# Top-2 experts of a decoder layer: from all experts on all tokens to rows sorted by expert

### What does this kernel compute?

```python
probs = jax.nn.softmax(xf @ w_router, axis=-1)                 # xf: 2048 x 128, 8 experts
top_vals, top_idx = jax.lax.top_k(probs, 2)
gates = top_vals / jnp.sum(top_vals, axis=-1, keepdims=True)
cw = jnp.einsum('tk,tke->te', gates, jax.nn.one_hot(top_idx, 8))
h1 = jnp.einsum('td,edh->eth', xf, w1)                         # hidden width 256
h3 = jnp.einsum('td,edh->eth', xf, w3)
y = jnp.einsum('eth,ehd->etd', jax.nn.silu(h1) * h3, w2)
out = jnp.einsum('etd,te->td', y, cw)
out = out + jax.nn.silu(xf @ sw1) * (xf @ sw3) @ sw2           # shared expert
```

### Which lines change?

Only the shared expert stays dense (four steps). For the rest, each group is routed as soon as its layer norm is transposed: VectorE ranks the eight probabilities, TensorE counts with products of ones and of a triangle which row of its expert's section of a DRAM tensor a token gets, and GpSimd scatters the normalised rows (128 features, then their destination and their gate: 520 bytes) there, 32 scatters of 128 rows. A plan of 39 tiles of 128 rows, each of one expert, is made by VectorE. The sync engine reads tile numbers into a register and loads each tile back; TensorE transposes it, ScalarE copies the tile's w1 and w3 out of the weights of all experts, which stay resident, at an address from a register, TensorE reads w2 at such an address, and GpSimd scatters 39 results by token. The two results of a token are then read back and added, group by group, ahead of the next layer norm. Products with the experts are plain fp32 in place of three fp32r products.

```diff
+RW = D + 2
+ROWS = E * N + 7 * P
...
+        x_areas = (R[:, 0, :, :].rearrange("p s n -> p (s n)"), G[:, 4, 1, :], G[:, 2, 0, :])
+        row_at = lambda i: x_areas[i // 15][:, i % 15 * RW:(i % 15 + 1) * RW]
+        y1_at = lambda i: (G[:, 5, i // 16, i % 16 * D:(i % 16 + 1) * D] if i < 32 else xnT[:, (i - 28) * D:(i - 27) * D])
...
-            for k in range(E + 1):
-                if k >= 2:
-                    sp.wait_ge(S["down0"], NG * (k - 1))
-                s = "w_e0b" if k % 2 else "w_e0a"
-                if k == 0:
-                    expert0(0, s, a["sw1"], a["sw3"], a["sw2"])
-                else:
-                    expert0(k % 2, s, a["w1"][k - 1], a["w3"][k - 1], a["w2"][k - 1])
...
+            sp.wait_ge(S["blank"], 1)
+            for first in range(0, ROWS, N):
+                n = min(N, ROWS - first)
+                sp.dma_start(row_dram[first:first + n].rearrange("(r p) c -> p r c", p=P), blank[:].unsqueeze(1).broadcast_to([P, n // P, RW]))\
+                    .then_inc(S["blank"], 16)
+
+            sp.wait_ge(S["a_out"], NG)
+            for e in range(E):
...
+            for g in range(NG):
+                sp.wait_ge(S["ln_xn_a"], 2 * NG + g + 1)
+                sp.wait_ge(S["ln_xn_b"], 2 * NG + g + 1)
+                if g:
+                    sp.wait_ge(S["rows_in"], 32 * g)
+                for k in range(2):
+                    sp.dma_start(rows[g][:, :, k, 0:D], xn[:, gb(g), :]).then_inc(S["rows_in"], 16)
+            sp.wait_ge(S["plan1"], 1)
+            sp.wait_ge(S["xs_sent"], 16 * 2 * B)
+            for i in range(NT):
+                first = sp.value_load(token[0:1, i:i + 1], min_val=0, max_val=E * N + 6 * P)
+                if i >= 4:
+                    wait(sp, f"xl{i % 4}", 16 * (i // 4))
+                sp.dma_start(row_at(i), row_dram[bass.ds(first, P), :]).then_inc(S[f"xl{i % 4}"], 16)
+            sp.wait_ge(S["y1_sent"], 16 * NT)
+            for g in range(NG):
+                sp.dma_start(y1_in(g).rearrange("p b k d -> p b (k d)"),
+                             y1_dram[NT * P:].rearrange("(t b k) d -> t b (k d)", t=T, k=2)[:, gb(g), :]).then_inc(S[f"y1_in{g}"], 16)
...
+            def send_rows(g, bs=range(GB)):
+                pool.wait_ge(S["ix_rdy"], g + 1)
+                pool.wait_ge(S["rows_in"], 32 * (g + 1))
+                for b in bs:
+                    for k in range(2):
+                        j = k * B + g * GB + b
+                        gp.indirect_dma_start(row_dram[:, :], bass.IndirectOffsetOnAxis(ap=first_pl[:, j:j + 1], axis=0), rows[g][:, b, k, :], None)\
+                            .then_inc(S["xs_sent"], 16)
+
+            ln_scale(2, range(NG - 1))
+            wait(pool, "blank_in", 16 * (E + 1))
+            send_rows(0, (0,))
+            ln_scale(2, (NG - 1,))
+            send_rows(0, range(1, GB))
+            for g in range(1, NG):
+                send_rows(g)
+            for i in range(NT):
+                wait(pool, "e_y", i + 1)
+                gp.indirect_dma_start(y1_dram[:, :], bass.IndirectOffsetOnAxis(ap=goes_to[:, i:i + 1], axis=0), y1_at(i), None)\
+                    .then_inc(S["y1_sent"], 16)
...
-            def hidden_upper(i):
-                if i >= 2:
-                    act.wait_ge(S["down0"], i - 1)
-                for m in range(M0):
-                    act.wait_ge(S["hid0"], M0 * i + m + 1)
-                    sc.copy(hl[:, i % 2, 0, m * GT:(m + 1) * GT], hidr[:, i % 2, m * GT:(m + 1) * GT])\
-                        .then_inc(S["hid_hi"], 1)
...
+            for s in range(NT + 2):
+                i = s - 2
+                if i >= 0:
+                    wait(act, "e_up", i + 1)
+                    if i >= 2:
+                        wait(act, "e_hid", i - 1)
+                    sc.activation(es_at(i), bank(2 + i % 2)[:, 0, 0:M0 * P], ACT.Silu).then_inc(S["e_silu"], 1)
+                if s < NT:
+                    e = act.value_load(tile_e[0:1, s:s + 1], min_val=0, max_val=E - 1)
+                    if s >= 4:
+                        wait(act, "e_up", s - 3)
+                    sc.copy(w13_now[:, s % 4, :], w13[:, bass.ds(e * (2 * M0 * P), 2 * M0 * P)]).then_inc(S["e_w"], 1)
+                    wait(act, "e_t_mm", s + 1)
+                    sc.copy(ext_at(s), bank(s % 2)[:, 0, 0:P]).then_inc(S["e_xt"], 1)
...
+            def route_choose(g):
+                bs = gb(g)
+                rank, chosen, probs = router[:, 2, bs], router[:, 3, bs], router[:, 1, bs]
+                dve.wait_ge(S["rt_exp"], g + 1)
+                for b in range(g * GB, (g + 1) * GB):
+                    v.max(top[:, b, :], router[:, 1, b, :])
+                for e in range(1, E):
+                    ins = v.tensor_tensor(pair1[:, :, e, 0:e], probs[:, :, 0:e], probs[:, :, e:e + 1].broadcast_to([P, GB, e]), ALU.is_equal)
+                step(ins)
+                step(v.tensor_reduce(rank, pair1, AX.X, ALU.add))
...
+                step(v.tensor_scalar(chosen, rank, 1.5, None, ALU.is_lt))
+                v.tensor_reduce(taken[:, g], chosen.rearrange("p b e -> p e b"), AX.X, ALU.add).then_inc(S["ch_rdy"], 1)
+                step(v.tensor_scalar(choice[:, 0, bs], rank, 0.5, None, ALU.is_lt))
+                v.tensor_tensor(choice[:, 1, bs], chosen, choice[:, 0, bs], ALU.subtract)
...
+                step(v.tensor_tensor(rows[g][:, :, :, D + 1], top[:, bs, 0:2], small[:, 1, bs].unsqueeze(2).broadcast_to([P, GB, 2]), ALU.mult))
+
+            def route_place(g):
+                bs = gb(g)
+                dve.wait_ge(S["pl_mm"], g + 1)
+                placed = bank(g)[:, 0, GB * E:2 * GB * E].rearrange("p (b e) -> p b e", b=GB)
+                step(v.tensor_tensor(at[:, :, bs], choice[:, :, bs], placed.unsqueeze(1).broadcast_to([P, 2, GB, E]), ALU.mult))
+                step(v.tensor_reduce(per_pair[:, 0].rearrange("p (k b) -> p k b", k=2)[:, :, bs], at[:, :, bs], AX.X, ALU.add))
+                v.tensor_copy(first_pl.rearrange("p (k b) -> p k b", k=2)[:, :, bs], per_pair[:, 0].rearrange("p (k b) -> p k b", k=2)[:, :, bs])\
+                    .then_inc(S["ix_rdy"], 1)
...
-            def hidden_lower(i):
-                for m in range(M0):
-                    dve.wait_ge(S["hid_hi"], M0 * nth(i) + m + 1)
-                    v.tensor_tensor(hl[:, i % 2, 1, m * GT:(m + 1) * GT], hidr[:, i % 2, m * GT:(m + 1) * GT],
-                                    hl[:, i % 2, 0, m * GT:(m + 1) * GT].bitcast(F32), ALU.subtract).then_inc(S["hid_lo"], 1)
...
+            for s in range(NT + 3):
+                i = s - 2
+                if 0 <= i < NT:
+                    wait(dve, "e_silu", i + 1)
+                    if i >= 3:
+                        wait(dve, "e_down", i - 2)
+                    v.tensor_tensor(eh_at(i), es_at(i), bank(2 + i % 2)[:, 0, M0 * P:], ALU.mult).then_inc(S["e_hid"], 1)
+                i = s - 3
+                if i >= 0:
+                    wait(dve, "e_down", i + 1)
+                    v.tensor_tensor(goes_to[:, i:i + 1], row_at(i)[:, D:D + 1], beside[:, i:i + 1], ALU.max)
+                    v.tensor_scalar(y1_at(i), bank(4 + i % 2)[:, 0, 0:D], row_at(i)[:, D + 1:D + 2], None, ALU.mult).then_inc(S["e_y"], 1)
+
+            for g in range(NG):
+                wait(dve, f"y1_in{g}", 16)
+                step(v.tensor_tensor(X[:, gb(g), :], X[:, gb(g), :], y1_in(g)[:, :, 0], ALU.add))
+                step(v.tensor_tensor(X[:, gb(g), :], X[:, gb(g), :], y1_in(g)[:, :, 1], ALU.add))
+                ln_stats(3, g)
+                if g:
+                    ln_norm(3, g - 1)
+                if g >= 2:
+                    ln_lower(3, g - 2)
...
+            def places(g):
+                wait(pe, "moe_const", 1)
+                pe.wait_ge(S["ch_rdy"], g + 1)
+                placed = bank(g)[:, 0, GB * E:2 * GB * E].rearrange("p (b e) -> p b e", b=GB)
+                chosen = router[:, 3, gb(g)]
+                if g == NG - 1:
+                    for c in range(NG):
+                        mm(bank(g)[:, 0, 2 * GB * E:2 * GB * E + E], ones[:], taken[:, c], start=c == 0, stop=c == NG - 1)
+                mm(placed, ones[0:1, :], first_row[:].rearrange("p (b e) -> p b e", b=GB), start=True, stop=False, skip_group_check=True)
+                for c in range(g):
+                    mm(placed, ones[:], taken[:, c:c + 1].broadcast_to([P, GB, E]), start=False, stop=False, skip_group_check=True)
+                for b in range(GB):
+                    mm(placed[:, b:], ones[:], chosen[:, b:b + 1].broadcast_to([P, GB - b, E]), start=False, stop=False, skip_group_check=True)
+                mm(placed, from_here[:], chosen, start=False, stop=True, skip_group_check=True).then_inc(S["pl_mm"], 1)
...
-            def down_T(c):
-                e, n = c // NG, nth(c)
-                pe.wait_ge(S["w2_split"], n // NG + 1)
-                for k in range(M0):
-                    pe.wait_ge(S["hid_lo"], M0 * n + k + 1)
```

(223 more changed lines are left out.)

226 lines of the change are left out of this document (52 added, 174 removed).

### Where does the old version spend its time?

The page is one execution under the profiler, slowest core; times in us unless marked ns, Lnnn a source line. Parts: engine busy times, 40 slices in busy tenths (PEclk is TensorE's granted clock), DMA queues, the critical chain, the costliest instruction groups (busy, mean ns, idle before and its releaser), DMA issues.

```text
span 925.2 us, 14908 instructions
## 1 busy us (share of the span) xinstructions
PE 802.7 (87%) x5193; PEld 592.3 (64%) x5193; DVE 758.9 (82%) x1384; ACT 516.5 (56%) x954; POOL 502.1 (54%) x501
## 2 busy tenths in 40 slices
PE   9977777777798999999998789998989998999881
PEld 7463232323266888888886567786766677888771
DVE  7479999999987489999889967786998979667663
ACT  5867666666638535555375132226665592088771
POOL 6669999999952022132149923546444300177773
PEclk9979999999999899999999989999999999999996
DMA  7000000000000031233000000000000040296554
GB/s 210 0 1 0 0 1 0 1 0 1 1 1 0 13 115 64 66 123 94 16 1 1 0 1 1 1 1 1 2 25 2 26 115 24 52 151 160 154 131 159
DMA packets 36741, 39.68 MB, mean 43 GB/s; under 512 B 5132, under 2 KB 28698, under 8 KB 35899
## 3 DMA queue, kind: packets, MB, share of 16 engines
q1 hardware_dynamic: 34170, 33.62, 11.9%
q0 software_dynamic: 2496, 5.12, 3.6%
HBM read 30.86 MB, written 7.86 MB: 42 GB/s over the span
## 4 chain that ended last, share of the span: by engine, by line
PE 34%; DVE 16%; POOL 12%; issue 6%; ACT 5%; DMA 2%; POOLq 0%; DVEq 0%; SPq 0%; ACTq 0%
PE ps L1820 9%; PE ps L2017 3%; POOL y_rows L664 3%; PE ps L1813 3%; PE ps L2194 2%; PE ps L2249 2%; POOL G L659 2%; DVE small L1589 2%; PE ps L2384 1%; POOL R L574 1%; PE ps L1893 1%; DVE R L1550 1%; PE ps L2239 1%; DVE G L1592 1%; POOL R L575 1%
## 5 line engine op out<-in xcount | busy, mean ns | idle before, releaser
L1820 PE MATMUL ps<-xhl,whl 128*128 128x512 f32 x576 | 143.8, 398 | 2.9 <-ACT G L874 1.8
L1820 PEld LDWEIGHTS ps<-xhl,whl 128*128 128x128 f32 x576 | 107.7, 190 | 27.7 <-issue 3.3
L1254 DVE TENSOR_TENSOR_SCAN R<-ps,R 128x1024 f32<-128x1024 f32 x43 | 97.7, 2279 | 10.4 <-POOL R L498 5.9
L489 POOL TENSOR_TENSOR R<-G,R 128x1024 f32<-128x1024 f32 x43 | 100.7, 2356 | 8.4 <-ACT R L735 4.3
L794 ACT ACTIVATE ps<-G,negAb,negA 128x508 f32<-128x508 f32 x128 | 95.0, 779 | 0.5 <-DVE R L1254 0.5
L1872 PE MATMUL ps<-bc,sel 96*128 96x512 bf16 x128 | 46.1, 387 | 47.3 <-ACT LN L742 23.0
L1893 PE MATMUL ps<-R,ident 128*128 128x512 f32 x172 | 82.0, 599 | 0.2 <-POOL R L498 0.2
L1872 PEld LDWEIGHTS ps<-bc,sel 96*128 96x128 bf16 x128 | 12.5, 98 | 98.7 <-ACT LN L742 36.0
L874 ACT ACTIVATE G<-ps 128x512 f32<-128x512 f32 x72 | 42.8, 599 | 58.4 <-PE ps L1820 56.7
L735 ACT COPY R<-ps 128x512 f32<-128x512 f32 x64 | 37.5, 586 | 66.3 <-PE ps L1872 66.3
L659 POOL DMA_INDIRECT G<-xn_rows,token x39 | 39.4, 1009 | 59.1 <-DVE per_tile L1752 45.8
(11 more groups left out here) (383 smaller groups left out, 2140.9 us busy)
## 6 DMA issues: line engine op xcount, KB each, us to landing
R<-in_exp_wi_dram SPq DMA_DIRECT2D x39, 256.0 KB, 3.8
G<-cw_by_expert SPq DMA_DIRECT2D x6, 1024.0 KB, 4.6
ew<-in_w_dram SPq DMA_DIRECT2D x24, 128.0 KB, 2.2
y_rows<-zeros SPq DMA_DIRECT2D x1, 2048.0 KB, 9.0
xn_rows<-LN SPq DMA_DIRECT2D x8, 256.0 KB
G<-in_exp_wo_dram SPq DMA_DIRECT2D x8, 256.0 KB, 4.8
G<-y_rows SPq DMA_DIRECT2D x4, 512.0 KB, 5.6
X<-in_x_dram SPq DMA_DIRECT2D x4, 256.0 KB, 3.2
```

The costliest lines, as they stand in the source:

```text
L489: gp.tensor_tensor(halves(dBu[i % 3]), duT[:, :, gcols(i // NS)], Bsb[:, i % 4:i % 4 + 1, :].broadcast_to([P, HI, GT]), ALU.mult).then_inc ...
L1254: v.tensor_tensor_scan(hst[i % 3], bank(2 * j, 2).rearrange("p h n -> p (h n)"), dBu[i % 3], 0.0, ALU.mult, ALU.add).then_inc(S["scanned"], 1)
L1820: ins = mm(mix(out) if n == N_WIN1 else out, whl[:, wslot(n), i, m * P:(m + 1) * P], rhs, start=k == 0, stop=k == 2)
```

### How fast was the old version?

| what | value |
|---|---|
| median of three runs | 922.12 us |
| profiled execution | 927.22 us, span 925.2 us |
| instructions | 14908 |
| busy PE / weight load | 802.7 us (87%) / 592.3 us (64%) |
| busy DVE / ACT / POOL | 758.9 (82%) / 516.5 (56%) / 502.1 us (54%) |
| costliest group, L1820 (fp32r products) | 143.8 us of PE, 576 products |

### What was predicted before the run?

TensorE was taken to bound the kernel in layer A (173.8 us): scatters end at 344, tiles start at 349 and take 80 us to 429, the tail ends at 447 instead of 466, 19 us less: 903 us, range 886 to 921.

### Faster or slower?

Run time went down by 0.98%.

| | kernel before | kernel after |
|---|---|---|
| median | 922.03 us (919.76 to 924.61, 6 runs) | 913.88 us (909.56 to 915.74, 6 runs) |
| profiled execution / its span | 927.22 / 925.2 us | 913.37 / 911.6 us |
| first product of the next layer | 466.19 us | 455.65 us |

The ratio is 0.9902, with a 95% interval of 0.9873 to 0.9931: 8.2 us. The time is inside the range that was given, but the gain is 8.2 us where 19 were forecast. The profiled execution of the kernel before took 5.2 us more than its median, so the difference of the medians is 8.2 us and that of the two traces 13.9. The page of the kernel after has these slices (22.8 us each); layer A and its tail lie in slices 13 to 20.

The account below looks back on a forecast made before the run.

Parts of the forecast that it names:

- first scatter of rows: Start of the new stage: VectorE ranks group 0, first indices there about 8 us in, at 300 us.
- time for the tiles: Sorted-tile loop: 39 tiles at 1.95 us with the pipeline's ends take 80 us, to 429.
- next layer's first product: End of the new stage: the next layer starts at about 447 us instead of 466, 19 us less.
- dense layer A bounds the kernel, on TensorE, and is replaced whole: Layer A, 292.44 to 466.19 us: 173.8 us, all on the path, bound by TensorE and replaced whole.
- 32 scatters take 44 us from the first index: GpSimd's row scatters in layer A: 32 at layer B's 1.39 us each take 44 us, ending at 344.
- Landing: After the last row scatter: landing takes 4.2 us, partly overlapped, before loading the first tile back, an estimated 3.
- the shared expert fits beneath the scatters and the tiles start when the rows are there: Before the tile loop: the shared expert fits beneath the chain of scatters; the loop starts at about 349 us.
- TensorE's clock stays out of the sum: Whole new stage: the prediction's sum has no term for TensorE's clock.
- a tile costs 1.95 us: Tile loop: TensorE about 1.8 us a tile at 0.134 us an instruction; 1.95 us taken.
- The case against the change: Tile loop: register loads and waits hold tiles at 2.5 us, loop 102, total 925; slower by over 0.3%: chance 0.12.
- the tail takes 18 us and later groups do not matter: After the tiles: landing 4.2, reading 5.6, adds and norm 8 us; later groups come faster than the next layer takes them.

### Why was the prediction right in its direction and wrong in its size?

The main cause of the measured outcome: the sorted tiles take 20.7 us less than forecast, but they start 18.7 us later and the next layer starts 10.7 us later behind them, because TensorE's fixed order puts other work ahead of what is ready. The largest single item is 60 filler products (products of the identity with itself that nobody reads) between the shared expert and the first tile: 13.56 us in the trace, and with only them taken away the kernel took 901.55 us instead of 913.88, 12.3 us less.

Point by point, forecast against trace:

| step | forecast | trace of the kernel after |
|---|---|---|
| first scatter of rows | 300 us | 296.8 us |
| last scatter ends, first row tile in place | 344, 349 us | 340.3, 344.6 us |
| first sorted tile on TensorE | 349 us | 367.65 us |
| time for the tiles | 80 us | 59.3 us |
| last tile to the next layer's first product | 18 us | 28.7 us |
| next layer's first product | 447 us | 455.65 us (466.19 before) |

**That dense layer A bounds the kernel, on TensorE, and is replaced whole: right.** In the kernel before TensorE was busy for 170.5 of the 174 us from 292 to 466. After the change the next layer starts 10.5 us sooner in the traces, and the median is 8.2 us lower.

**That 32 scatters take 44 us from the first index: right in the sum.** They took 43.5 us (296.8 to 340.3). One took less than the 1.39 us forecast, 0.96 us and 0.30 between, which is 40 us for 32; the other 3 us went to GpSimd's own part of the layer norm and a wait for the last group's rows to be placed, which were not in the sum, so the close agreement is partly luck. Landing was put at 4.2 us, as for layer B's gathers, and took 2.3. The Trainium skill, "DMA: Bandwidth & Descriptors", Anatomy of one DMA — SWDGE (gpsimd) path, gives about 2.0 us plus bytes over 436,000 per us; for 66,560 bytes that is an estimated 2.15 us, and the trace agrees with 2.3 for these scatters, though not for the gathers by index, which took 4.2.

**That the shared expert fits beneath the scatters and the tiles start when the rows are there: wrong, and this is the step that failed.** The sum took the chain of rows for the only one and did not follow TensorE's own order. On that engine stood, in this order, the whole routing of four groups, the whole shared expert (330.76 us to 351.58, where the next products start), the weight products and the 60 fillers. The rows were in place at 344.6 us, 23 us before the engine took them up: 9.6 us of that are the shared expert and the weight products, 13.4 the fillers. The fillers were put at nothing although their count is in the change's text: at the 0.134 us that the forecast itself took for an fp32 instruction, their 120 make 16 us. With the fillers away the time was 901.55 us. With the first shared step also done where TensorE waits in the routing it was 896.16 us, another 5.4.

**That TensorE's clock stays out of the sum: wrong.** The forecast said nothing of it. In the routing TensorE was busy 27.3 of 45 us in many short products, and the granted clock was 0.50, the 1.2 GHz level, from 290 to about 335 us; before the change the three stretches of 10 us from 290 us had 0.83, 0.88 and 0.78. Eight small fp32 instructions of the last group took 1.85 us that take 0.95 at the full clock, and eight like them, in every group's chain from choice to place, took 1.85 us against 1.04. With 38 filler products put into the waits of the routing (and the 60 fillers away) the clock there was two thirds, the shared expert began 6.5 us sooner than in the kernel after, and the kernel took 894.51 us, 7.0 less than with the 60 away and no others put in. The Trainium skill, "TensorE: Matmul & The Clock Gate", Part 1: The HAM clock gate, says that the default state is throttled and activity releases the throttle; the traces agree, with 0.50 in the routing without the 38 products and 0.67 to 0.69 with them.

**That a tile costs 1.95 us: mis-sized, by 20.7 us in all, in the kernel's favour.** It took 1.45 us. Of the 1.95 us, 1.8 were TensorE's work and 0.15 a margin for waits, and most of the error is in the work: it was priced at 0.134 us an instruction, a group's busy time over its count. Here too that quotient is 0.133 (33.2 us, 249 instructions), but the engine was busy without a break and took one every 0.111 us (405 in 45 us). The busy times of the groups overlap: the two groups of products of the tiles alone add up to 52.4 us within the 45. The margin was not needed either, as the products show no idle time. TensorE is a limit, as forecast: its pace is that of the fillers (120 in 13.56 us). But ScalarE's part, 1.26 us of work (0.62, 0.38 and 0.26, two of which overlap by 0.1) and 0.27 of issue, fills the same 1.45 us, and no run shows which of the two would hold a shorter tile. The case against the change had put a tile at layer B's 2.5 us and the time at 925. That belongs to a loop with more work (8 products instead of 6, two activations of 512 columns), and did not come.

**That the tail takes 18 us and later groups do not matter: wrong by 10.7 us.** The way to the first group's readiness was well sized: 427.0 to 445.6 us, 18.6. But the first product came at 455.65. TensorE transposes all four groups first, with fillers between, and VectorE needs 2.9 to 4.0 us from one group's first add to the next one's (two adds of 0.69, statistics, norm and lower part). With the tail's fillers away the stretch from the first add to the first product was 17.3 us instead of 19.9, at a clock of 0.69 instead of 0.92, and the total was the same within its intervals (900.01 against 901.55 us). So what is left of this stretch is mostly VectorE's chain, which was busy for 14.9 of the 17.3 us; that an order with the first group's products ahead of the last transposition would win it back is argued from the trace and was not tried.

Why the sum was off by only 11 us although three of its terms were off by 10 to 21: a loop forecast 20.7 us too slow stood against a start 18.7 too early and a tail 10.7 too short, and those leave 8.7 us at the next layer's first product. That errors of opposite sign met is luck. The kernel without the 60 fillers comes within 1.5 us of the forecast (901.55 against 903), and there too because a late start and a long tail meet a fast loop: its tiles start at 357.2 us and the next layer at 445.6, against 349 and 447.

### What carries over to other kernels?

When a dense stage is replaced by a chain of routing, transfers and short loops, draw up the order of work of each engine as well as the chain of data: the later of the two sets the start, and here it was TensorE's own queue by 23 us. Price every product that is there only to keep the clock, where it stands: 60 of them in front of work that was ready cost 12.3 us, while 38 in the routing's waits saved 7.0. Moving real work into one of those waits served too (5.4 us from one step of the shared expert); both together were not tried. And price a stream of instructions by its count over the time of a stretch without idle time, not by a group's mean: 0.111 against 0.133 us here made 0.3 us a tile.

### What did the runs show of the hardware?

- From 290 to 335 us, the routing for the most part, TensorE was busy for 27.3 of 45 us, mostly in short products, and was granted the lower clock throughout (0.50). One block of twelve 128x512 products put into it (4.44 us) was followed by instructions at the full clock (0.95 us for eight instead of 1.85, granted 1.00).
- Filler products can shorten a chain that they stand in: from one group's place products to the next one's took 11.9, 9.9 and 9.3 us, and 10.8, 8.3 and 7.2 with fillers put ahead of each.
- fp32 instructions of 128 columns followed one another every 0.111 us at the full clock (405 in 45 us), while the rows of the same stretch give a group's busy time over its count as 0.133.
- TensorE reading its second operand at an address from a register, with a register load in each tile, left no gap in the trace while other products stood between: 125 such instructions with 0.0 us of idle time ahead of them. At the last two tiles, where none do, 0.27 and 0.34 us of issue stand ahead.
- An indirect scatter of layer A holds GpSimd for 0.96 us, with 0.30 us of issue where nothing is waited for, whether its rows have 520 bytes or 512, and lands in 2.2 to 2.3 us. Layer B's gathers by index land in 4.0 us in the same kernel.
